# A four-stage transformer block on eight cores: sums of the first attention by columns of ones, its first patch in front, and the rounding of weights on GpSimd

### Which function is being tuned?

```python
x = x + tanh(g_xattn[0]) * L0_xattn(layernorm(x), ctx, mask)      # first attention
x = x + tanh(g_ffn[0])   * L0_ffn(layernorm(x), w, scales)        # float8 feed-forward
x = x + tanh(g_xattn[1]) * L1_xattn(layernorm(x), ctx, ...)       # second attention
x = x + tanh(g_ffn[1])   * L1_ffn(layernorm(x), A, B, Wr, br)     # low-rank experts

# first attention: the 512 columns are 4 patches of 128 positions; 8 heads of 8 features
q, k, val = Wq @ xp + bq, Wk @ xp + bk, Wv @ cp + bv              # 64 x 128 each
attn = softmax(where(mask > 0, q_h.T @ k_h / sqrt(8), -1e9))
o    = gelu(val_h @ attn_h.T, approximate=False)
out  = (Wo @ o + bo) * mask

# the feed-forward
q_in, q_w = fp8(x / input_scale), fp8(w / weight_scale)           # clip to +-448, float8_e4m3fn
out = fp8((q_in * input_scale) @ (q_w * weight_scale).T / output_scale) * output_scale
```

### Which lines change?

In the first attention the exps are taken with no sums and the probabilities are not scaled. Two of the unused columns of each head's slot of values are set to one (one per group), so the value product gives the sums as two more rows of each head. Each patch's result is copied to SBUF, transposed, multiplied by the reciprocals of its sums, and transposed back; the Gelu reads 64 rows instead of 128, and the output product has 64 rows. Results of patches alternate between two banks. The keys, queries and normalised x are made in two parts, patch 0 and patches 1 to 3, instead of two halves; ScalarE alone copies the queries. Scores of blocks 4 to 7 are formed ahead of the transposes of blocks 1 and 3 instead of 0 and 2. The value projection stands behind the transposes of block 0. VectorE makes all copies of transposed probabilities. GpSimd does the rounding of weight chunks 0 to 2 in three passes (`wm`, `wt`, `wu`) and the clip; chunk 3 is rounded on VectorE, ahead of `y0`. The scaling `ws` gets a second operation, a multiplication by 1.0. The keys product of the second attention moves behind the first attention, and its values product behind the output product.

```diff
             def transposes(n):
-                pe.wait_ge(S["norm"], n + 1)
+                if n < BANKS:
+                    pe.wait_ge(S["probs"], n + 1)
+                else:
+                    pe.wait_ge(S["norm"], n - BANKS + 1)
...
+            def out0_flip(w):
+                if w < WIN - 1:
+                    pe.wait_ge(S["oraw"], w + 1)
+                else:
+                    pe.wait_ge(S["oraw_dve"], 1)
+                pe.transpose(O0T[w % 2], oraw[:, w, :], ident).then_inc(S["o0t_mm"], 1)
+
+            def out0_back(w):
+                pe.wait_ge(S["on0"], w + 1)
+                pe.transpose(ON0T[0:E0, w * P:(w + 1) * P], on0[:, w, :], ident).then_inc(S["on0t_mm"], 1)
...
             for n in range(BANKS):
-                if n % 2 == 0 and n + S_LEAD < BANKS:
-                    score_pair(n + S_LEAD)
+                if n % 2 == 1 and n + S_LEAD - 1 < BANKS:
+                    score_pair(n + S_LEAD - 1)
                 if n == BANKS - 1:
                     last_transposes(n)
                 else:
                     transposes(n)
+                if n == 0:
+                    pe.wait_ge(LD["ctxn"], 16)
+                    pe.wait_ge(S["k0"], 1)
+                    for w in range(WIN):
+                        last = mm(V0P[:, w * E0:(w + 1) * E0], ctxn[:, w * P:(w + 1) * P], w0[:, WV0:WV0 + E0],
+                                  start=True, stop=True)
+                    last.then_inc(S["v0_mm"], 1)
+                if n == 4 or n == 6:
+                    out0_flip(n // 2 - 2)
                 if n > 0:
                     values(n - 1)
             values(BANKS - 1)
+            out0_flip(WIN - 2)
+            for w in range(WIN - 2):
+                out0_back(w)
+            out0_flip(WIN - 1)
+            out0_back(WIN - 2)
+            pe.wait_ge(LD["wkv1"], 16)
+            pe.wait_ge(LD["ctxt"], 16)
+            keys1_mm(0)
+            out0_back(WIN - 1)
+            for c in range(1, NCH):
+                keys1_mm(c)
             pe.wait_ge(S["gelu"], 1)
...
+                    if n < BANKS:
+                        last = act.activation(out, src, ACT.Exp, bias=nmax[:, n, h:h + 1])
+                    else:
+                        last = act.activation(out, src, ACT.Exp, bias=nmax[:, n, h:h + 1],
+                                              accum_out=psum_[:, n - BANKS, h:h + 1])
...
+            weight_size(0)
             for n in range(2, BANKS):
                 probs(n)
-                if n in (2, 4, 6):
-                    weight_size(n // 2)
-                if n - 2 in ACT_COPIES:
-                    probt_copy(n - 2)
+                if n in (2, 4, 5):
+                    weight_size(n // 2 if n < 5 else NCH - 1)
+                if n % 2 == 1:
+                    out0_copy(n // 2 - 1)
...
+            def out0_scale(w):
+                dve.wait_ge(S["o0t_mm"], w + 1)
+                heads = O0T[w % 2].rearrange("p (h c) -> p h c", h=GH)
+                dve.reciprocal(rec0[:, w, :]..., heads[:, :, HEAD_ROWS:HEAD_ROWS + GROUPS]).then_inc(S["rec0"], 1)
+                dve.wait_ge(S["rec0"], w + 1)
+                dve.tensor_tensor(on0[:, w, :]..., heads[:, :, 0:HEAD_ROWS]..., rec0[:, w, :]..., ALU.mult).then_inc(S["on0"], 1)
...
+            row_max(2)
+            keys0(3)
+            row_max(3)
+            probt_copy(0)
+            for n in range(S_LEAD, BANKS, 2):
+                row_max(n)
+                probt_copy(n - 3)
+                row_max(n + 1)
+                probt_copy(n - 2)
+            out0_scale(0)
+            probt_copy(BANKS - 3)
+            probt_copy(BANKS - 2)
+            out0_scale(1)
+            last_probt_copy(BANKS - 1)
+            out0_copy(WIN - 1)
+            out0_scale(WIN - 2)
+            out0_scale(WIN - 1)
...
+            weight_round(NCH - 1)

             dve.wait_ge(LD["maskb"], 16)
             for h in range(2):
                 at = slice(h * HALF, (h + 1) * HALF)
                 dve.wait_ge(S["y_mm"], h + 1)
...
-                pool.tensor_scalar(ws[:, c, :], wf8[:, c, :], inv[:, 1:2], None, ALU.mult).then_inc(S["ws"], 1)
+                pool.tensor_scalar(ws[:, c, :], wf8[:, c, :], inv[:, 1:2], 1.0, ALU.mult, ALU.mult).then_inc(S["ws"], 1)
+
+            def weight_round(c):
+                pool.wait_ge(S["wa"], c + 1)
+                pool.tensor_scalar(wm[:, c, :], wa[:, c, :], SIZE_MAX, FP8_FLOOR, ALU.min, ALU.max).then_inc(S["wm"], 1)
+                pool.wait_ge(S["wm"], c + 1)
+                pool.wait_ge(S["ws"], c + 1)
+                pool.tensor_tensor(wt[:, c, :], wm[:, c, :], ws[:, c, :], ALU.subtract).then_inc(S["wt"], 1)
+                pool.wait_ge(S["wt"], c + 1)
+                pool.tensor_tensor(wu[:, c, :], wm[:, c, :], wt[:, c, :], ALU.subtract).then_inc(S["wu"], 1)
...
-            weight_scale(0)
-            weight_scale(1)
-            norm(0)
-            norm(1)
-            weight_scale(2)
-            norm(2)
...
-            half_norm(BANKS - 1)
-            weight_scale(3)
-            weight_clip(0)
-            weight_clip(1)
-            weight_clip(2)
+            for c in range(NCH - 1):
+                weight_scale(c)
+                weight_round(c)
+                weight_clip(c)
+            weight_scale(NCH - 1)
             root(1)
             weight_clip(3)
             root(2)
```

More of the change, by code:

```diff
@@ L26 @@
 MASK_ROW = GH * DH0
+HEAD_ROWS = GROUPS * DH0
 MASK_BIG = 2.0 ** 60
@@ L93, in flamingo_block @@
         xln0 = sb("xln0", [P, DM]); q0 = sb("q0", [P, DM]); k0 = sb("k0", [P, GH, DM])
[L94 to L97 removed]
+        v0 = sb("v0", [P, WIN, GROUPS, GH, SLOT]); g0 = sb("g0", [E0, DM])
+        oraw = sb("oraw", [P, WIN, P]); rec0 = sb("rec0", [P, WIN, H0]); on0 = sb("on0", [P, WIN, E0])
+        nmax = sb("nmax", [P, 2 * BANKS, BH]); psum_ = sb("psum_", [P, BANKS, BH])
+        prec = sb("prec", [P, BANKS, BH])
         prob = sb("prob", [P, P_BUFS, BH, P]); probt = sb("probt", [P, 2, BH * P])
@@ L122, in flamingo_block @@
         O, A = bank("O"), bank("A")
-        K0P, Q0P, V0P, KV1 = [A, O], [PT[1], PT[0]], A, A
         HALF = DM // 2
+        K0P, Q0P, V0P, KV1 = [A, O], [PT[1], PT[0]], A, O
+        O0, O0T, ON0T = [O[:, 0:P], A[:, 0:P]], [O[:, P:2 * P], A[:, P:2 * P]], PT[0]
         WQ1_MEAN, WLOW_MEAN, RSB = SC[3], PT[1], PT[0]
@@ L152, in probt_bank @@
             return PT[n % T_BANKS][:, at]
[L154 to L162, removed]
         @block.sync
@@ L238, in last_transposes @@
             def last_transposes(n):
-                pe.wait_ge(S["norm_half"], n // BANKS + 1)
-                pe.wait_ge(S["probs"], n)
+                if n < BANKS:
+                    pe.wait_ge(S["probs_half"], 1)
+                else:
+                    pe.wait_ge(S["norm_half"], 1)
+                    pe.wait_ge(S["probs"], n)
                 for h in range(BH):
                     if h == BH // 2:
-                        pe.wait_ge(S["norm"], n + 1)
+                        if n < BANKS:
+                            pe.wait_ge(S["probs"], n + 1)
+                        else:
+                            pe.wait_ge(S["norm"], n - BANKS + 1)
                     last = pe.transpose(probt_bank(n, h), prob[:, n % P_BUFS, h, :], ident)
@@ L252, in values @@
                 b = n % BANKS
[L253 to L258, removed]
+                pe.wait_ge(S["probt"], n + 1)
                 pair = b // 2
                 if n < BANKS:
-                    out = O[:, pair * P:(pair + 1) * P]
-                else:
+                    if n == 0:
+                        pe.wait_ge(S["k0"], WIN)
+                        pe.wait_ge(S["v0"], 1)
+                    if n == 2:
+                        pe.wait_ge(S["v0"], 1)
+                    out = O0[pair % 2]
+                    if b % 2 == 0 and pair >= 2:
+                        pe.wait_ge(S["on0"], pair - 1)
+                else:
+                    if n == BANKS:
+                        pe.wait_ge(S["gelu"], 1)
                     out = O1[pair % 2][:, 0:P]
@@ L272, in values, with keys1_mm, patches, mask0_mm @@
                 last.then_inc(S["pv"], 1)
[L274 to L281, removed]
+            def out0_flip(w):
+                if w < WIN - 1:
+                    pe.wait_ge(S["oraw"], w + 1)
+                else:
+                    pe.wait_ge(S["oraw_dve"], 1)
[3 more added lines that the diff above has]
+                pe.transpose(ON0T[0:E0, w * P:(w + 1) * P], on0[:, w, :], ident).then_inc(S["on0t_mm"], 1)
+            def keys1_mm(c):
+                last = mm(KV1[:, 0:P], wkv1[:, c, 0:P], ctxt[:, c, :], start=c == 0, stop=c == NCH - 1)
+                if c == NCH - 1:
+                    last.then_inc(S["kv1_mm"], 1)
+            def patches(n):
+                return slice(0, P) if n == 0 else slice(P, DM)
+            def mask0_mm(n):
+                at = patches(n)
+                mm(K0P[n][:, at], erow[:, :], mrow[:, at], start=True, stop=False)
```

(159 more changed lines are left out.)

54 lines of the change are left out of this document (28 added, 26 removed).

### What did one profiled run look like?

One profiled execution on the slowest core, in us unless ns is written; L12 is line 12 of the kernel. 1 busy time (PEld: TensorE's weight loads), 2 busy tenths in 40 slices (PEclk: granted clock), 3 DMA queues, 4 the chain that ended last, 5 costly groups with the idle time before them and its releaser, 6 DMA issues.

```text
span 73.7 us, 1338 instructions; the slowest of 8 cores (73.0 to 73.7 us)
## 1 busy us (share of the span) xinstructions
PE 62.2 (84%) x430; PEld 37.1 (50%) x430; DVE 52.0 (71%) x127; ACT 42.3 (57%) x173; POOL 29.8 (40%) x38
## 2 busy tenths in 40 slices
PE   5999797398998578999499899999799998998450
PEld 2334465374765336643175289776465553446120
DVE  0079977977999489999949973656899884064440
ACT  0610249999989995983339321399999910112300
POOL 6230049999455799507100020006959730002000
PEclk9999999965899999999999999999999999999999
DMA  0958899999830000000000000000000000000004
GB/s 8 273 69 203 288 371 406 316 348 330 308 118 0 0 4 0 0 0 0 0 9 0 0 0 0 0 0 0 0 0 9 4 0 0 0 0 0 0 0 142
DMA packets 2312, 5.91 MB, mean 80 GB/s; under 512 B 385, under 2 KB 897, under 8 KB 2050
## 3 DMA queue, kind: packets, MB, share of 16 engines
q1 hardware_dynamic: 2016, 5.69, 24.4%
q10 hardware_dynamic: 290, 0.15, 0.7%
HBM read 5.57 MB, written 0.26 MB: 79 GB/s over the span
## 4 chain that ended last, share of the span: by engine, by line
PE 34%; DVE 21%; ACT 17%; DMA 12%; issue 7%; POOL 3%; SPq 1%; DVEq 1%; ACTq 0%
DMA wf<-in_wf 12%; ACT prob L445 11%; PE SC L218 7%; PE SC L305 5%; PE PT L235 4%; PE O L289 3%; ACT wa L468 3%; PE O L270 2%; DVE bn L557 2%; POOL rs L821 2%; DVE nmax L613 2%; DVE probt L624 2%; PE PT L427 2%; DVE wt L635 2%; PE A L270 2%
## 5 line engine op out<-in xcount | busy, mean ns | idle before, releaser
L445 ACT ACTIVATE prob<-SC,nmax 128x128 f32<-128x128 f32 x64 | 22.8, 422 | 2.8 <-DVE nmax L613 2.8
L826 POOL TENSOR_TENSOR prob<-prob,prec 128x512 f32<-128x512 f32 x14 | 14.7, 1059 | 10.8 <-DVE prec L618 10.8
L445 ACT ACTIVATION_READ_ACCUMULATOR prob<-SC,nmax 128x1 f32 x64 | 16.6, 263 | 0.0
L613 DVE TENSOR_REDUCE nmax<-SC 128x4 f32<-128x512 f32 x16 | 10.7, 678 | 2.7 <-PE SC L218 2.6
L821 POOL TENSOR_TENSOR rs<-ve,halfm 128x1 f32<-128x1 f32 x4 | 2.4, 604 | 20.0 <-DVE ve L561 20.0
L235 PE MATMUL PT<-w,prob 128*128 128x128 f32 x56 | 9.6, 300 | 0.9 <-POOL prob L826 0.7
L235 PEld LDWEIGHTS PT<-w,prob 128*128 128x128 f32 x56 | 6.5, 148 | 4.6 <-POOL prob L826 2.8
L843 POOL TENSOR_SCALAR ws<-wf,inv 128x512 f32<-128x512 f32 x4 | 6.5, 1633 | 4.8 <-DMA wf<-in_wf 4.8
L624 DVE COPY probt<-PT 128x512 f32<-128x512 f32 x11 | 7.4, 677 | 0.4 <-PE PT L235 0.2
L193 PE MATMUL SC<-warm_src 128*128 128x512 bf16 x20 | 6.9, 505 | 0.9 <-POOL warm_src L850 0.9
L218 PE MATMUL SC<-k,q 64*128 64x256 f32 x32 | 5.0, 436 | 2.3 <-ACT prob L445 1.8
(11 more groups left out here) (150 smaller groups left out, 105.9 us busy)
## 6 DMA issues: line engine op xcount, KB each, us to landing
wf<-in_wf SPq DMA_DIRECT2D x2, 512.0 KB, 9.1
wq<-in_wq SPq DMA_DIRECT2D x1, 1024.0 KB, 10.8
wo<-in_wo SPq DMA_DIRECT2D x1, 1024.0 KB, 12.6
wkv<-in_wkv SPq DMA_DIRECT2D x1, 512.0 KB, 10.5
wlow<-in_wlow SPq DMA_DIRECT2D x1, 272.0 KB, 12.6
x<-in_x SPq DMA_DIRECT2D x1, 256.0 KB, 2.8
ctxn<-in_ctxn SPq DMA_DIRECT2D x1, 256.0 KB, 9.1
ctxt<-in_ctxt SPq DMA_DIRECT2D x1, 256.0 KB, 10.7
```

The costliest lines, as they stand in the source:

```text
L445: last = act.activation(prob[:, n % P_BUFS, h, :], SC[n % S_BANKS][:, h * P:(h + 1) * P], ACT.Exp, bias=nmax[:, n, h:h + 1], accum_out=psu ...
L613: dve.tensor_reduce(nmax[:, n, :], SC[n % S_BANKS][:, :].rearrange("p (h j) -> p h j", h=BH), AX_X, ALU.max, negate=True).then_inc(S["nmax ...
L826: pool.tensor_tensor(at, at, prec[:, n, :].unsqueeze(2).to_broadcast([P, BH, P]), ALU.mult)\
```

### How long did it take before?

| | before |
|---|---|
| time, 3 runs | 76.84 us median (76.03 to 77.19) |
| profiled execution | 75.56 us; span 73.7 us from the first to the last instruction (slowest core; 73.0 to 73.7) |
| granted clock of TensorE, mean by core | 0.975 to 1.000 |
| busy share: PE, DVE, ACT, POOL | 84%, 71%, 57%, 40% |
| 11.1 to 25.9 us (14.8): PE, DVE, ACT, POOL busy | 11.92, 12.47, 14.52, 11.69 us; clock 0.88 |
| 25.9 to 29.3 us (3.4) | 2.62, 3.26, 2.50, 3.40 us; clock 1.00 |
| 29.3 to 33.2 us (3.9) | 3.90, 3.76, 3.62, 1.16 us; clock 1.00 |

### What was predicted before the run?

The prediction took ScalarE to carry the first attention and GpSimd's row to hold y: y at 27 to 29 us instead of 30.54 gains 1.5 to 3.5, less some 0.5 for the clock, about 2 us: 74.9 us, range 73.2 to 77.6.

### What happened to the run time?

The edit hardly moved the run time (+0.47%).

| | before | after |
|---|---|---|
| time | 76.39 us median of 20 runs (75.3 to 78.1) | 76.18 us median of 20 runs (75.68 to 76.31) |
| ratio after to before | | 1.0047, 95% interval 1.0028 to 1.0065 |
| profiled execution, its slowest core's span | 75.56 us, 73.7 us | 76.12 us, 74.3 us |
| spans of the cores | 73.0 to 73.7 us | 72.9 to 74.3 us |
| start of `y0`, median of the 8 cores | 30.0 us | 29.9 us |

The ratio leaves out the runs in which a whole die was disturbed, so it can lie above 1 although the plain median of all runs is lower. The kernel became slower by about half a per cent, so all the work that the change took off the attention brought nothing.

A forecast was written before the change was run, and what follows sets the result against it.

The forecast's parts named there:

- The attention gets shorter by accumulator reads that fall away: ScalarE, first attention: without the sum reads 0.25 us a head instead of about 0.35, some 3 us less for 32 heads.
- The exps start at 9.0: ScalarE, first attention: with the first patch in front, exps start at about 9.0 us instead of 11.14.
- the early end of the forecast for y, 27: Start of y, the first attention's output: forecast at 27 to 29 us instead of 30.54; 27 is the early end.
- y waits for GpSimd's row: Ahead of y, VectorE's rounding of the last chunk waits for GpSimd's fourth scaling, which stands behind three whole chunks.
- The row ends at 25 to 27.5: GpSimd's passes: from 13.4 us, 14.1 us of work ending near 27.5, or about 25 at 0.6 us a two-operation pass.
- the sum that gave 27.5: GpSimd from 13.4 us: three clips, limits and scalings at 0.86 us mean, six subtractions at 1.06, together 14.1 us.
- a gain of 1.5 to 3.5 us: Start of y: at 27 to 29 us instead of 30.54, after VectorE's two passes of 0.68 us each.
- y started at 30.54 before: Baseline start of y in the kernel before, 30.54 us, against which the gain was counted.
- All behind y moves with it: Work after y: one chain, so it shifts by as much as y does.
- the clock costs 0.5 us: TensorE idle behind its filler products, waiting for rounded activations: next products perhaps at the lower clock, some 0.5 us off the gain.
- The forecast way to the other side: GpSimd: float32 limits and scalings keep 1.6 us, y at about 33.5, kernel about 79.5 us; slower by over 2% given 0.22.

### Why was the prediction wrong?

The prediction was 74.9 us, 2 us faster; measured was a ratio of 1.0047, some 0.4 us slower. Its sum started from 76.84 us, the median of three runs, while the ratio puts the kernel before at about 75.8 us (76.18 / 1.0047). So the times are only 1.3 us apart, but what the change does was missed by 2.4 us.

**The main cause.** The change moved the rounding of three chunks of the float8 weights to GpSimd, and left VectorE's rounding of the fourth chunk, which needs GpSimd's fourth scaling, ahead of y (`y0`, the output of the first attention). So GpSimd's row of passes, from 14.52 to 28.90 us, became what the start of y waits for. The first attention did end 2.2 us earlier (its Gelu at 27.04 instead of 29.23), but VectorE waited 2.4 us for the fourth scaling on each of the eight cores, and y started at 29.9 instead of 30.0 us in the median of the cores. With two of three passes left out for two chunks the kernel took 73.32 us (0.9667); with all work done and only the fourth chunk's rounding moved behind y, it took 73.53 us (0.969). Both edits take this wait away; both also keep TensorE at the full clock behind y, which is 0.8 to 0.9 us of the 2.7 to 2.9 us that they gain over the changed kernel.

**The attention gets shorter by accumulator reads that fall away: right.** From four exps to what follows them it was 1.00 us instead of 1.38, so 0.25 us a head, as forecast. Three copies of probabilities left ScalarE, but three copies of results (0.28 to 0.38 us each) came to it. With the rounding put back on VectorE, all else of the change kept, the kernel was 1.4% faster than the old one (74.80 us, 0.9862).

**The exps start at 9.0: wrong, 10.48.** ScalarE's program has the second copy of the queries ahead of them, and its product on TensorE stands behind the first scores (done only at 9.96). The value product came at 12.28 instead of 11.42, since it stands behind the transposes of the first block, which wait for these exps. The last value product then ended at 24.7, not at 22.5 to 23, and the output product at 28.2, not near 26. This miss was hidden by the longer wait for GpSimd. With only the fourth chunk's rounding moved behind y, y started at 27.2 to 27.7, when its product was done, so the early end of the forecast for y, 27, was nearly out of reach in any case.

**y waits for GpSimd's row: right as a mechanism. The row ends at 25 to 27.5: this step failed.** It ended at 28.90 on the slowest core, and at 28.1 or later on all. Against the sum that gave 27.5, the row started 1.1 us later (14.52, not 13.4, since the first size stands on ScalarE behind the late copy of the values). Its passes took 0.7 us less: 13.4 us instead of 14.1, with the six subtractions at 1.27 each, not at the 1.06 of the multiplication with a broadcast factor, and the others at 0.61 to 0.70, not 0.86. And 1.0 us went into gaps, a term that the sum had not at all: 0.07 to 0.08 us ahead of each of the nine passes that wait for the one before, and 0.10 ahead of each of three scalings. These together are the 1.4 us. The prediction then took the middle, 2.5 us, of a gain of 1.5 to 3.5 us, that is y at 28.0, better than the 28.9 to which its own row prices led; y started at 30.26 on the slowest core.

On the subtraction the Trainium skill, "GPSIMD Engine Reference", section 3.1, gives about 2.6 cycles per element for two inputs; at 1.2 GHz that is an estimate of 1.11 us for 512 elements. The trace has 1.27 us, 0.16 us above this estimate. The multiplication in the kernel before, at 1.06, was no measure for it.

**y started at 30.54 before: true of the one core read.** That core had run at a clock of 0.83 from 10 to 20 us; the median of the cores was 30.0. Against the median, y at 27 to 29 is a gain of 1 to 3 us and not of 1.5 to 3.5.

**All behind y moves with it: right at full clock** (13.3 us from y to the start of the second attention's product with its reciprocal roots, 13.2 before), **and the clock costs 0.5 us: too small.** TensorE waited 1.46 us between its filler products (products whose result nobody reads, there to keep it busy) and the rounded activations, and three cores of the profiled execution then ran at half the clock for most of the stretch from 37 to 40 us. In each of the 20 runs at least one core had a mean clock of 0.977 or less, and the slowest core's span was 73.9 to 74.5 us; the cores above that clock had a median of 72.9, those at or under it 74.1. As the metric takes the slowest of eight, a chance that each core has alone becomes nearly a certainty. Six more filler products brought the time to 75.41 us (0.9934), so this cost is 0.8 to 0.9 us. It is why the result fell to the slower side: with y hardly moved and the clock kept, the kernel was 0.7% faster than the old one.

In the Trainium skill, "TensorE: Matmul & The Clock Gate", Part 1, it says that "the default state is throttled, and activity releases the throttle"; by that rule, an idle wait risks the half rate and filler work keeps the full one, and the trace agrees in part: with 1.46 us of idle time the clock was 0.53 from 38 to 41 us on core 6 and 1.00 on core 0, with it filled 1.00 on all eight.

**The forecast way to the other side did not occur.** It had the float32 passes keep 1.6 us, which by the prediction's own terms gives y at 33.5, 3.0 us later than before, and so 79.8 us rather than the 79.5 stated. With the second operation they took 0.61 to 0.70. The kernel became slower by another sum of small terms.

What stays open: how much each part of the first attention's change (no sums, first patch in front, the order of the scores) brought was not tried one by one, nor the rounding on VectorE with its last chunk behind y, nor why some cores keep the clock through a wait in which others lose it.

### What carries over to other kernels?

When work moves to an engine off the critical path, add up that engine's whole row from its first input to the thing that somebody waits for, with 0.07 to 0.1 us ahead of each pass, as measured here, and look where its consumer stands in program order: here moving two passes on VectorE behind the urgent work gained 3.5% over the changed kernel, while the gain of the attention itself had been hidden. Read a baseline on the median core beside the slowest, and count a risk of the clock as if it occurs when the slowest of eight cores is the metric. Before pulling an instruction forward into idle time, check that all its inputs are there on every core. With the first size of the weights put ahead of ScalarE's second copy of the queries, the kernel took 76.92 us (1.0108): on three of eight cores y started at 31.2 to 31.7 us instead of the 27.6 to 28.0 of the cores whose load came early, about 1 us of it with the late load and the rest with the low clock behind the wait.

### What did the runs show of the hardware?

- On GpSimd a scaling of 128x512 float32 by one operation took 1.56 to 1.83 us; the same with a second operation, a multiplication by 1.0, took 0.69 to 0.70. The Trainium skill, "GPSIMD Engine Reference", section 3.1, gives a best case of 769 ns for 512 elements in a tight loop; the two-operation form was somewhat under it, the one-operation form at twice that, and the measurement decides.
- A subtraction of two 128x512 tensors on GpSimd took 1.27 us, whether its output was float32 or bfloat16; a multiplication by a factor broadcast along the row took 1.04 to 1.06 in the mean. Which of the two differences, the operation or the broadcast, makes it cheaper was not tried.
- Waits of TensorE of 1.46 us (ahead of the float8 product) and of 1.9 to 2.3 us (in the first attention, with the first size put earlier) were followed by 1.2 GHz on some cores for several microseconds, and not on others that waited as long; one core kept the full clock through a wait of 3.01 us.
- One load of the same bytes landed at 9.7 us on one core and at 10.8 on another of the same execution.
